# Mamba layer of a ViT tower: the tap products of the second direction interleaved with the first direction's delta projection, z and one bias issued later, warming products ahead of the scan left out

### Which function is being tuned?

```python
def _one_direction(xz, conv_w, conv_b, x_proj_w, dt_w, dt_b, A_log, D):
    d_inner = xz.shape[1] // 2                       # 384
    xin, z = (xz[:, :d_inner], xz[:, d_inner:])
    xc = jax.nn.silu(_causal_depthwise_conv(xin, conv_w, conv_b))      # 4 taps
    x_dbl = jnp.einsum('bdl,cd->bcl', xc, x_proj_w)
    dt_r = x_dbl[:, :DT_RANK]                        # 12 rows
    Bm = x_dbl[:, DT_RANK:DT_RANK + D_STATE]         # 16 rows
    Cm = x_dbl[:, DT_RANK + D_STATE:]
    dt = jax.nn.softplus(jnp.einsum('brl,dr->bdl', dt_r, dt_w) + dt_b[None, :, None])
    A = -jnp.exp(A_log)
    y = _selective_scan(xc, dt, A, Bm, Cm, D)
    return y * jax.nn.silu(z)
```

### What was edited?

z's products over the first 128 inputs move behind direction 0's convolution, and ScalarE's silu of z behind the silu of direction 0. The convolution of direction 1 is cut by tiles: between its tiles stand direction 0's rank products, delta projection and B columns, and direction 1's delta bias. The five warming products ahead of the first transpose go.

```diff
@@ ScalarE
-            act.wait_ge(m_z, 1)
-            act.activation(zgate[:], zgate[:], ACT.Silu).then_inc(m_zg, 1)
             for d in range(2):
                 act.wait_ge(m_cv, d + 1)
                 act.activation(xc[:, d], by_token(PS[:, CONV_BANKS[d], 0:CT * TOK]), ACT.Silu).then_inc(m_silu, 1)
+                if d == 0:
+                    act.wait_ge(m_z, 1)
+                    act.activation(zgate[:], zgate[:], ACT.Silu).then_inc(m_zg, 1)
             act.preload_act_table_set("natural_log_exp_and_others")
@@ TensorE
-            for c in range(CT):
-                mm = pe.matmul(z_at(c), W["m_in"][:, 1, c], xT[:, 2, 0], start=False, stop=True, skip_group_check=True)
-            mm.then_inc(m_x, 1)
-            pe.wait_ge(s_twice, 3)
-            channel_bias(RAW_BANKS[1], W["m_dtb"][:, 1])
-
-            def convolve(d):
-
-                for c in range(CT):
+
+            def convolve(d, first=0, last=CT):
+
+                for c in range(first, last):
                     pe.wait_ge(m_diag, (d * CT + c + 1) * TAPS)
...
-                mm.then_inc(m_cv, 1)
+                if last == CT:
+                    mm.then_inc(m_cv, 1)
 
             pe.wait_ge(m_pad, 1)
             convolve(0)
-            convolve(1)
+            for c in range(CT):
+                mm = pe.matmul(z_at(c), W["m_in"][:, 1, c], xT[:, 2, 0], start=False, stop=True, skip_group_check=True)
+            mm.then_inc(m_x, 1)
+            convolve(1, 0, 1)
...
             dt_rank(0)
+            convolve(1, 1, 2)
             dt_raw(0)
             b_columns(0)
+            pe.wait_ge(s_twice, 3)
+            channel_bias(RAW_BANKS[1], W["m_dtb"][:, 1])
+            convolve(1, 2, CT)
             dt_rank(1)
...
-            keep_warm(4, bank=0)
-            warm_through(((m_dt, 1),), bank=0)
             transpose_dtu(0)
             form_inputs(0)
```

### Where does the old version spend its time?

How to read it: one execution, slowest core, us unless ns; L and a number is a source line. 1 busy time by engine, 2 the same in 40 slices (tenths; PEclk the granted TensorE clock), 3 DMA queues, 4 the chain that set the end, 5 groups by cost and what they waited for, 6 DMA issues and landing times.

```text
span 124.2 us, 2338 instructions; the slowest of 8 cores (119.6 to 124.3 us)
## 1 busy us (share of the span) xinstructions
PE 109.6 (88%) x945; PEld 78.0 (63%) x945; DVE 57.5 (46%) x150; ACT 43.9 (35%) x121; POOL 25.2 (20%) x31
## 2 busy tenths in 40 slices
PE   6948996899899998989498999998798889999990
PEld 6935565635688997863134677976476633457770
DVE  0004284463542203943989369936373606544202
ACT  4000344304999215412933996000146003232100
POOL 2001010100001011380078756803010203000000
PEclk9999999967999999555557999999999999999999
DMA  4899999999999999805098920000000000000000
GB/s 87 205 273 302 314 341 341 296 319 297 348 359 335 314 326 350 342 37 170 17 196 220 412 89 0 0 5 0 0 0 5 0 0 0 0 5 0 0 0 16
DMA packets 4001, 19.63 MB, mean 158 GB/s; under 512 B 492, under 2 KB 1164, under 8 KB 2712
## 3 DMA queue, kind: packets, MB, share of 16 engines
q1 hardware_dynamic: 3992, 19.50, 50.2%
HBM read 19.44 MB, written 0.06 MB: 157 GB/s over the span
## 4 chain that ended last, share of the span: by engine, by line
PE 74%; DVE 12%; DMA 5%; ACT 4%; issue 2%; SPq 0%; DVEq 0%
PE PS L1219 9%; PE PS L923 8%; PE PS L1193 8%; PE PS L1325 7%; DMA w_embed<-in_embed 5%; PE PS L1302 5%; PE PS L1121 4%; PE PS L969 4%; PE PS L1305 3%; PE PS L1315 3%; PE PS L974 2%; PE PS L1154 2%; DVE w_a_wo L780 2%; PE PS L1078 2%; PE PS L1174 2%
## 5 line engine op out<-in xcount | busy, mean ns | idle before, releaser
L923 PE MATMUL PS<-w_embed 128*128 128x128 f32 x100 | 17.7, 312 | 1.6 <-DVE h L612 0.4
L923 PEld LDWEIGHTS PS<-w_embed 128*128 128x128 f32 x100 | 14.4, 204 | 5.0 <-issue 1.7
L1193 PE MATMUL PS<-w_a_qk,moe_hidden 64*128 64x512 f32 x24 | 9.6, 888 | 2.7 <-DVE attn_qk L738 1.8
L339 POOL TENSOR_TENSOR rstd<-variance_eps,neg_half 64x1 f32<-64x1 f32 x6 | 3.5, 594 | 37.5 <-DVE variance_eps L576 37.5
L1325 PE MATMUL PS<-w_m_down,w_m_up 128*64 128x192 f32 x96 | 8.5, 329 | 0.0
L1325 PEld LDWEIGHTS PS<-w_m_down,w_m_up 128*64 128x64 f32 x96 | 6.6, 137 | 1.3 <-issue 0.5
L923 PE MATMUL PS<-warm_zeros 128*128 128x128 f32 x28 | 5.5, 386 | 1.0 <-POOL euler L332 1.0
L1302 PE MATMUL PS<-w_m_up,xT 128*64 128x384 f32 x32 | 6.0, 499 | 0.4 <-DVE xT L581 0.4
L550 ACT ACTIVATE w_a_qk<-PS 128x768 f32<-128x768 f32 x4 | 3.2, 808 | 8.4 <-PE PS L1305 8.4
L923 PEld LDWEIGHTS PS<-warm_zeros 128*128 128x128 f32 x28 | 5.3, 297 | 1.0 <-POOL euler L332 1.0
L506 ACT ACTIVATE w_m_down<-moe_hiddenT,ssm_neg_a 128x63 f32<-128x63 f32 x24 | 5.9, 334 | 0.0
(11 more groups left out here) (227 smaller groups left out, 214.1 us busy)
## 6 DMA issues: line engine op xcount, KB each, us to landing
w_m_down<-in_m_down SPq DMA_DIRECT2D x5, 1152.0 KB, 27.2
w_m_up<-in_m_up SPq DMA_DIRECT2D x4, 1152.0 KB, 27.7
w_m_up<-in_m_up SPq DMA_DIRECT2D x1, 1296.0 KB, 14.9
w_m_up<-ssm_c_scratch SPq DMA_DIRECT2D x2, 512.0 KB, 5.2
w_attn<-in_attn SPq DMA_DIRECT2D x1, 864.0 KB, 22.0
w_embed<-in_embed SPq DMA_DIRECT2D x1, 768.0 KB, 6.5
w_a_qk<-in_a_qk SPq DMA_DIRECT2D x1, 768.0 KB, 9.0
w_a_v<-in_a_v SPq DMA_DIRECT2D x1, 576.0 KB, 11.1
```

The costliest lines, as they stand in the source:

```text
L923: pe.matmul(PS[:, bank, 256:384], operand, operand, start=True, stop=True)
L1193: mm = pe.matmul(PS[:, k + s, :], duT[half(s), d, c], b_diag[half(s), d].rearrange("p n t -> p (n t)"), start=True, stop=True)
```

### How fast was the old version?

| what | value |
|---|---|
| time, median of 3 runs | 125.83 us (124.55 to 125.9) |
| the profiled execution's own time | 126.28 us |
| its span, slowest core (core 5) | 124.3 us; cores 119.6 to 124.3 |
| busy TensorE / VectorE / ScalarE / GpSimd | 88% / 46% / 35% / 20% |
| granted TensorE clock, core 5, us 48-50, 50-66, 66-68, 68-94 | 0.95, 0.50, 0.79, 1.00 |
| the same, core 1 (span 119.6), us 44-48, 48-56, 56-60, 60-94 | 0.93, 0.50, 0.79, 1.00 |
| products that move, core 5: z (6 passes), direction 1's bias (2) | 0.81, 0.38 us |
| direction 0's rank (6), delta (6), B columns (10 of 12) | 0.48, 0.88, 0.54 us |

### What did the forecast say?

TensorE was taken to bound the slow core's stretch; removing warming products (2.43 us), against exp 1.5 us later, should net 1.3 to 1.4 us and reach the end: 124.4 us, range 122.4 to 126.8.

### What happened to the run time?

New time over old: 1.033, so slower.

The changed kernel takes 130.45 us (median of 4 runs, 129.53 to 130.61) where the kernel before takes 125.87 us (124.55 to 126.47): ratio 1.033, 95% interval 1.024 to 1.042. It is slower. In the profiled execution (130.4 us) the spans of the cores are 121.0 to 128.4 us; before they were 119.6 to 124.3.

A forecast was written before the change was run, and what follows sets the result against it.

The forecast's parts named there:

- the sum: Direction 1's convolution: x padded at 41.44, plus 5.30 us of taps and 3.1 us of small products, ends at about 49.85.
- the idle time ahead of the transposes: TensorE would idle for about 2 us before the transposes, which could take from the gain through the clock.
- denser ones that might put off its fall: Denser products up to 50 us may delay the clock's fall; at full clock form_inputs of unit 0 would shrink by 1 us.
- The slower end: Without warming products the clock returns 5 to 6 us later, costing about 3 us: 127.4 us; slower by over 1%, 0.21.
- The gain from the missing products: Before the transposes: warming products taking 2.43 us go; delta times x was ready at 52.21, transposes started at 55.10.
- the first direction's earlier delta projection: Direction 0's delta is projected almost 2 us earlier, but exp cannot use that and comes 1.5 us later, at about 51.5.
- both terms: Missing warming products against exp 1.5 us later: transposes start at about 53.75 instead of 55.10, gain 1.3 to 1.4 us.

### Why was the prediction wrong?

**The main cause.** The change moves z's products and a bias out of the place ahead of the first direction's taps. On TensorE they had filled the time in which VectorE pads x for these taps, the products of the convolution. Without them TensorE stands for 0.54 us, and on seven of eight cores its granted clock then falls to half at 39.4 to 43.3 us, where it held until 46.9 to 49.9 us before. 48 passes of taps, which took 5.30 us at full clock, take 9.42 us on the slowest core, and the products put between them slow down as well. With z's products alone put back in front of the taps the changed kernel took 123.91 us instead of 130.45, ratio 0.982 to the kernel before (0.973 to 0.991); with three products that nothing reads put into the wait it took 125.81 (ratio 0.983, 0.971 to 0.995; by the medians of all runs 0.996). With only z and the bias moved behind those taps in the old kernel, taps unmixed and warming products kept, it took 132.15 us against 126.29. So the place of z made all of the loss.

**The step that failed** is the sum that put the end of the second direction's taps 8.8 us behind the start of x's padding (49.85 less 41.08), adding taps and small products at the durations of the full clock. It ran on from x's padding without a word on what TensorE does while it waits for it. On the core whose clock held, the silu behind those taps starts 9.2 us behind the padding (48.40 less 39.24), close to the sum; on the slowest core it starts 15.3 us behind (56.11 less 40.79). The prediction looked for danger to the clock only in the idle time ahead of the transposes, some 10 us later, and took the products up to 50 us for denser ones that might put off its fall; the fall came 7 us earlier on the slowest core (42.5 against 49.8 us).

**The slower end that was named** had the right direction, a third of the size (127.4 us, 1.6 above the kernel before, where 4.6 was measured) and the wrong cause. It said that without the warming products the clock would come back 5 to 6 us later than at 66.4 us, with no working for the delay; by stretches of 1 us it had come back at 66.9 on the old kernel's slowest core. With them put back the changed kernel took 131.41 us, and with them alone taken out of the old kernel the time fell to 122.41 us, ratio 0.971 (0.956 to 0.986). At half clock they took 2.5 us of the path to the first scan, and no run shows that the clock came back earlier for them: without them it stayed at half for at most 13.7 us, where it had stayed there for 17.1 on five cores.

**What held.** The gain from the missing products was priced at 2.4 to 2.9 us of earlier transposes; alone it is 2.5 (11.52 us behind the padding instead of 14.02). That the first direction's earlier delta projection is worth nothing held too: exp, the first step of softplus that needs the loaded table, waits for that table, the table for the silu of the second direction, and that for the products which now stand ahead of its last tap. On the core whose clock held, exp starts 2.0 us later than in the old kernel (10.80 against 8.84 us behind the padding), where 1.5 was forecast. The 1.28 us of the table is what the Trainium skill gives for a load in "ScalarE: Activation LUTs", "What ACT_TABLE_LOAD costs" (about 1283 ns), and this trace agrees. On the one core where the clock held, both terms together left little: the transposes came 13.14 us behind the padding, where the old kernel's eight cores had 13.36 to 14.13, and its span did not move. With z's products put back in front they came at 12.5 on seven of eight cores, and the time was 123.91 us.

**What stays open** is why this wait lets the clock fall, and why one core in the changed kernel, and two with only z and the bias moved, kept the full clock through the same 0.54 us. Its length alone does not decide: earlier, between 28.6 and 32.2 us, TensorE stands still for 0.50 to 0.52 us at full clock on all eight cores of both kernels, and on none does the clock fall within the next 9 us. The Trainium skill, "TensorE: Matmul & The Clock Gate", "What's actually happening", says that the monitor of TensorE's activity runs free of the kernel, so that the point of a change depends on where the work falls in it; no run here shows that. The two states of its table, 1.2 and 2.4 GHz, agree with the rows: stretches of 1 us away from a change read 0.50 or 1.00.

### What carries over to other kernels?

Products that seem free to move may be what keeps TensorE busy while another engine makes its next operand; before moving them, look for the wait that opens in their old place, and if one opens ahead of a long run of products, price that run at half clock as well, as one of the ways it may go. Judge warming products by where the clock stands when they run: ten passes took 2.43 us on the path at half clock, where ten of the same shape take 1.11 us at full clock at 37.16 us on the same core, and the old kernel with nothing but these products taken out had the lowest time of all (122.41 us). Work that is moved earlier gains nothing while what uses it waits for a table that is loaded behind the last work before it.

### What did the runs show of the hardware?

- 0.54 us without a matmul, after a stretch of full clock, was followed by a fall to half within 0.3 to 2.4 us on seven of eight cores, and the clock stayed low for over 20 us on each of them, although the matmul records fill 42 to 54 us on the slowest core without a gap. With the wait filled, by three products or by z's, the clock held to 46.3 us or longer on all sixteen cores. Waits of 0.50 to 0.52 us between 28.6 and 32.2 us, at full clock too, were not followed by a fall within 9 us.
- Ten passes of the identity at half clock (2.5 us) did not bring the clock back; on the slowest core of each kernel it came back at about 66.9 us with them and at about 61.5 us without them, 5.8 and 4.4 us behind the start of the products that make the second unit's scan inputs (61.08 and 57.12 us).
